# Layer 0 linear attention: the normaliser applied to the mapped queries, and one folded matrix for the layer

**Trace summary.** One profiled execution on the slowest core, in us unless ns is written; L12 is line 12 of the kernel. 1 busy time (PEld: TensorE's weight loads), 2 busy tenths in 40 slices (PEclk: granted clock), 3 DMA queues, 4 the chain that ended last, 5 costly groups with the idle time before them and its releaser, 6 DMA issues. The chain is left out here.

```text
span 5102.4 us, 82034 instructions
## 1 busy us (share of the span) xinstructions
PE 4615.7 (90%) x23801; PEld 3976.8 (78%) x23804; DVE 3014.8 (59%) x9491; ACT 922.4 (18%) x1891; POOL 2693.6 (53%) x2741
## 2 busy tenths in 40 slices
PE   7898667899999999999999889999999999999997
PEld 6687656778888888888888777878888888888786
DVE  6979954467677777767777444343434444444442
ACT  0000011112212212221221021222222222222222
POOL 4656513266665666666563465555554555554530
PEclk9969999899999999999999999999999999999998
DMA  3000014133333333333332433333232333333320
GB/s 87 1 1 1 1 39 120 37 112 104 105 102 100 105 101 103 101 102 102 101 106 74 135 103 92 93 91 95 89 96 86 96 88 92 90 93 91 93 71 8
DMA packets 208069, 421.43 MB, mean 83 GB/s; under 512 B 63809, under 2 KB 124385, under 8 KB 207713
## 3 DMA queue, kind: packets, MB, share of 16 engines
q0 software_dynamic: 115200, 314.73, 21.8%
q1 hardware_dynamic: 85169, 77.10, 4.9%
q10 hardware_dynamic: 7344, 26.12, 1.5%
HBM read 372.46 MB, written 45.31 MB: 82 GB/s over the span
## 5 line engine op out<-in xcount | busy, mean ns | idle before, releaser
L1773 POOL DMA_INDIRECT gather_region<-table,idx_stage x2400 | 2296.9, 957 | 1583.8 <-PE ps L1850 717.2
L1850 PE MATMUL ps<-gather_region,acc 128*125 128x257 f32 (+1 forms) x4800 | 1214.6, 397 | 82.8 <-DVE acc L1804 76.8
L1850 PEld LDWEIGHTS ps<-gather_region,acc 128*125 128x125 f32 x4800 | 922.3, 196 | 243.6 <-DVE acc L1804 88.7
L2637 PE MATMUL ps<-work,acc 128*128 128x250 f32 x4000 | 905.7, 375 | 4.4 <-ACT work L2485 4.4
L1804 DVE TENSOR_SCALAR acc<-iota_free,gather_region 128x125 f32<-128x125 f32 x2416 | 678.8, 358 | 306.3 <-PE ps L1850 160.7
L2637 PEld LDWEIGHTS ps<-work,acc 128*128 128x128 f32 x4000 | 747.5, 190 | 87.7 <-ACT work L2485 3.9
L2400 DVE SCALAR_TENSOR_TENSOR x_res<-ps,work,x_res 125x256 f32 (+1 forms) x700 | 303.7, 475 | 638.6 <-PE ps L273 636.3
L2485 ACT ACTIVATE work<-ps,col_bias 128x250 f32<-128x250 f32 x1000 | 414.4, 466 | 1404.0 <-PE ps L2637 1403.5
L273 PE MATMUL ps<-acc,work 128*125 128x256 f32 x2800 | 660.8, 379 | 0.0
L273 PEld LDWEIGHTS ps<-acc,work 128*125 128x125 f32 x2800 | 525.5, 188 | 75.1
L647 PEld LDWEIGHTS ps<-gather_region,acc 128*100 128x100 f32 x3990 | 440.2, 189 | 134.8 <-DVE gather_region L485 127.3
(11 more groups left out here) (304 smaller groups left out, 3926.6 us busy)
## 6 DMA issues: line engine op xcount, KB each, us to landing
gather_region<-table,idx_stage POOLq DMA_INDIRECT x2400, 2.8
window_blocks<-gather_region SPq DMA_DIRECT2D x102, 250.0 KB, 2.1
gather_region<-window_blocks ACTq DMA_DIRECT2D x51, 500.0 KB, 4.1
table<-work SPq DMA_DIRECT2D x50, 250.0 KB
x_res<-in_x SPq DMA_DIRECT2D x5, 1250.0 KB
acc<-table SPq DMA_DIRECT2D x25, 250.0 KB
out<-x_res SPq DMA_DIRECT2D x25, 250.0 KB
acc<-in_L_ffn_expert_w SPq DMA_DIRECT2D x3, 1536.0 KB
```

The lines of the kernel that those rows point to most:

```text
L1773: nc.gpsimd.indirect_dma_start(out=m.long_rows[:, n % LONG, 0:D], out_offset=None, in_=m.table[layer], in_offset=bass.IndirectOffsetOnAxis ...
L1850: nc.tensor.matmul(m.ps[0:T, 6 + k, 0:width], m.long_hot[:, slot % RINGS * PRODUCTS + j, :], m.long_rows[:, n % LONG, 0:width], start=n % ...
L2637: last = nc.tensor.matmul(ps[:, bank, o * GN:(o + 1) * GN], w[:, at + e, h, o * P:(o + 1) * P], of[:, h, :], start=h == 0, stop=h == 1)
```

**Old kernel.**

- time, median of 3 runs: 5103.34 us (5099.82 to 5106.95)
- the profiled execution's own time: 5104.09 us
- its span in the profile: 5102.4 us
- PE busy: 4615.7 us, 90% of the span
- DVE busy: 3014.8 us, 59%
- ACT busy: 922.4 us, 18%
- POOL busy: 2693.6 us, 53%
- from 2000 to 2300 us, in the loop of layer 0: PE, DVE, POOL busy: 284.91, 214.15, 185.29 of 300 us
- 25 executions of L1096 (`o_vector`), first and last start: 1033.7 and 2766.6 us

**Task.**

```python
q = feature_map(xn @ wq + bq)              # elu + 1, 8 heads of 32 channels
k = feature_map(xn @ wk + bk)
v = xn @ wv + bv
kv = einsum('blhd,blhe->bhde', k, v)       # 32 x 32 for each head, one for the whole graph
k_sum = k.sum(axis=1)
qkv = einsum('blhd,bhde->blhe', q, kv)
normalizer = einsum('blhd,bhd->blh', q, k_sum) + 1e-06
x = x + (qkv / normalizer[..., None]).reshape(b, l, 256) @ wo + bo
```

**Modification.** The normaliser divides one value for each head and node, and `kvd` mixes channels only inside a head, so the mapped queries can be divided instead of the product. `norm_vector` now multiplies `qf` by the reciprocal and leaves `oT`. `o_tensor` and `o_vector` are gone. `kvd` and the output weights become one matrix, once, in the lead-in: `fold_tensor` transposes `kvd` and multiplies it with the weights, `fold_scalar` copies both results, the second over `m.w[:, 4]`. In the loop `y_tensor` moves from step 7 to step 6, and `y_vector` from behind the last slot of a turn to place n == 8, ahead of the wait for the last expert result.

```diff
     def q_vector(dve, g):
...
-        dve.wait_ge(s["o"], g)
+        dve.wait_ge(s["oT"], g)
...
     def norm_vector(dve, g):
         dve.wait_ge(s["norm"], g + 1)
         chain.link(nc.vector.tensor_scalar(rn, halves(3), 1e-6, None, ALU.add))
         nc.vector.reciprocal(rn, rn).then_inc(s["rn"], 1)
-
-    def o_vector(dve, g):
-        dve.wait_ge(s["o"], g + 1)
         dve.wait_ge(s["rn"], g + 1)
-        nc.vector.tensor_tensor(oT, halves(3), rn, ALU.mult).then_inc(s["oT"], 1)
+        nc.vector.tensor_tensor(oT, qf, rn, ALU.mult).then_inc(s["oT"], 1)
...
+    def fold_scalar(act, part):
+
+        act.wait_ge(s["kvo"], part + 1)
+        to = kvd if part == 0 else m.w[:, 4, :, :]
+        nc.scalar.copy(to, ps[:, 4, 0:to.shape[1] * to.shape[2]].rearrange("p (h e) -> p h e", h=2)).then_inc(s["kvo_sb"], 1)
...
-    def o_tensor(pe, g):
-        pe.wait_ge(s["rn"], g + 1)
+    def fold_tensor(pe, part):
+
+        if part == 0:
+            pe.wait_ge(s["diag"], 4)
+        else:
+            pe.wait_ge(s["kvo_sb"], 1)
         for h in range(2):
-            last = nc.tensor.matmul(ps[:, 3, h * GN:(h + 1) * GN], kvd[:, h, :], qf[:, h, :], start=True, stop=True)
-        last.then_inc(s["o"], 1)
+            if part == 0:
+                last = nc.tensor.transpose(ps[:, 4, h * P:(h + 1) * P], kvd[:, h, :], m.ident[:, :])
+            else:
+                last = nc.tensor.matmul(ps[:, 4, h * D:(h + 1) * D], kvd[:, h, :], m.w[:, 4, h, :], start=True, stop=True)
+        last.then_inc(s["kvo"], 1)

     def y_tensor(pe, g):
         pe.wait_ge(s["oT"], g + 1)
+        pe.wait_ge(s["kvo_sb"], 2)
...
     # experts, vector(dve), turn(g)
-                    elif n == 7:
-                        beside["o_vector"](dve, g + 2)
+                    elif n == 8:
+                        beside["y_vector"](dve, g + 2, g * 2 + 5)
...
             for n in at_end:
                 slot(n)
-            if beside and fed:
-                beside["y_vector"](dve, g + 2, g * 2 + 5)
...
     # experts, scalar(act) and tensor(pe), lead-in
+                if n in (SLOTS + 2, SLOTS + 3):
+                    beside["fold_scalar"](act, n - SLOTS - 2)
...
+                if n in (SLOTS + 2, SLOTS + 3):
+                    beside["fold_tensor"](pe, n - SLOTS - 2)
...
     # experts, tensor(pe), turn(g)
                     elif step == 4:
                         beside["norm_tensor"](pe, g + 2)
                     elif step == 6:
-                        beside["o_tensor"](pe, g + 2)
-                    elif step == 7:
                         beside["y_tensor"](pe, g + 2)
```

More of the change, by code:

```diff
@@ L1188, in mix0_beside @@
             "diag_vector": diag_vector, "xn_vector": xn_vector, "q_vector": q_vector, "qf_vector": qf_vector,
-            "norm_vector": norm_vector, "o_vector": o_vector, "y_vector": y_vector, "rows_scalar": rows_scalar,
+            "norm_vector": norm_vector, "fold_scalar": fold_scalar, "y_vector": y_vector, "rows_scalar": rows_scalar,
             "exp_scalar": exp_scalar, "xT_scalar": xT_scalar, "q_scalar": q_scalar, "start_tensor": start_tensor,
             "rows_tensor": rows_tensor, "kv_tensor": kv_tensor, "sum_tensor": sum_tensor, "turn_tensor": turn_tensor,
-            "q_tensor": q_tensor, "norm_tensor": norm_tensor, "o_tensor": o_tensor, "y_tensor": y_tensor}
+            "q_tensor": q_tensor, "norm_tensor": norm_tensor, "fold_tensor": fold_tensor, "y_tensor": y_tensor}
 def mix1(nc, m, s, chain):
@@ L2297, in along @@
                         beside["norm_vector"](dve, g)
-                    if k == 3:
-                        beside["o_vector"](dve, g)
                     if k == 4:
@@ L2617, in along @@
                         beside["norm_tensor"](pe, g)
-                    if k == 3:
-                        beside["o_tensor"](pe, g)
                     if k == 4:
@@ L2812, in gps_kernel @@
                                                       "chunk_tile_out chunk_tile_in edges_placed scatter_staged scattered0 scattered1").split()}
-        beside_marks = {**mix0_marks, "norm": whole_marks["counted"], "rn": whole_marks["totalled"], "qmax": whole_marks["edges_placed"]}
+        beside_marks = {**mix0_marks, "norm": whole_marks["counted"], "rn": whole_marks["totalled"], "qmax": whole_marks["edges_placed"],
+                        "kvo": mix0_marks["o"], "kvo_sb": whole_marks["zero_set"]}
         one, two = m.long_chain, m.short_chain
```

**After the run.** Run time went down by 1.7%.

The changed kernel takes 5018.27 us (median of 4 runs, 5001.73 to 5022.19) against 5101.72 us for the kernel before, measured beside it (4 runs): a ratio of 0.9833, 95% interval 0.981 to 0.9855. The profiled execution took 5017.97 us, its span is 5016.2 us.

A forecast was written before the change was run, and what follows sets the result against it. Layer 0's loop was taken as bound by PE, idling at two places VectorE ends. 1.1 + 1.0 - 0.65 + 1.4 = 2.85 us a turn, 66 us over 23 turns, plus 10 us for the clock: 5028 us, range 4998 to 5062.

The forecast's parts named there:

- The matmuls of `o_tensor`, 1.1 us a turn: Layer 0's loop, each of 23 turns: these matmuls go, saving 1.1 us of PE.
- The wait before the output matmuls, 1.0 us gone and 0.65 us new: Each turn: PE's 1.0 us wait for `o_vector` goes; a wait of 0.6 to 0.7 us for the multiplication comes.
- `y_vector` out of the chain, 1.4 us a turn: Turn's end: two additions of about 0.7 us leave VectorE's chain, so PE's 2.8 us wait should fall by 1.4.
- The clock, counted with 10 us of at most 39: Behind the turn-start wait: granted clock 0.55 for 3.5 us may stay high, up to 39 us; a quarter, 10 us, counted.
- The reason for counting only a quarter of it: VectorE, nearly saturated up to the reciprocal, may keep the clock's gain as a longer wait at the output matmuls.
- The fold in the lead-in, 2 to 4 us: Lead-in, once: folding costs 2 to 4 us, about what the lead-in's two groups save.
- The way to the slower side: PE's gain becomes waits for VectorE; the multiplication delays its list 0.67 us a turn: 15 us more, 5119 us; slower 0.03.

**Why the prediction was right.**

The forecast was 5028 us, from 66 us for four terms in each of 23 turns and 10 us for the clock. The kernel got faster by 83 us (5101.72 to 5018.27 us), and the loop of layer 0 holds 84.5 us in the two traces. The main cause is that PE lost less time at the start of a turn, where it waits for the one-hot matrices at the end of a VectorE chain: the wait there fell from 58.5 to 29.7 us, and the matmuls behind it ran at a granted clock of 1.00, where it had been 0.51 to 0.70 over the next 3.5 us in 18 of 21 turns; that is worth about 28 us. Together they are 57 of the 84.5 us, and the missing matmuls of `o_tensor` are 24 us of the rest. Moving `y_vector` out of the chain brings nearly those 57 us by itself: with that move alone the loop was 55.8 us shorter. It is not the only way to them: the fold alone, with `y_vector` left in the chain, brought 12 us of the wait and about 22 us by the clock.

- **The matmuls of `o_tensor`, 1.1 us a turn: right.** The changed kernel's PE is busy 24.0 us less in the loop than a kernel with `y_vector` moved alone, which has the same clock (1605.6 against 1629.6 us); 23 turns of 1.1 us are 25.
- **The wait before the output matmuls, 1.0 us gone and 0.65 us new: the new wait was too small.** It is 0.90 us a turn (20.6 us in 23 turns, 22.9 before). The multiplication takes 0.68 us as expected, but PE was there before the reciprocal had ended and waits for the end of that as well. The term is worth 0.1 us a turn and not 0.35.
- **`y_vector` out of the chain, 1.4 us a turn: right, a little large.** The wait fell from 2.8 to 1.4 us a turn, 28.8 us in the loop, since it stands in 21 turns and not in 23. The additions cost nothing at their new place: VectorE still waits 2.11 us for PE behind them. The chain as it was told lacked its longest member, a pause of 2.9 us a turn ahead of the router (below).
- **The clock, counted with 10 us of at most 39: the mis-sized term.** It gave about 28 us. The most was also a little less than 39 us: 3.5 us at 0.55 lose 1.6 us, and 21 turns have the wait, which makes 33 us. With `y_vector` moved alone, PE executes the same matmuls as before and is busy 28.7 us less. With the old wait filled by five unused matmuls a turn, and nothing else changed, the loop gets 26.8 us shorter although PE does more. So in the kernel before the idle stretch brought the clock down from the upper of its two levels (2.4 GHz) towards the lower one (1.2 GHz): 0.55 was granted for 3.5 us behind a wait of 2.84 us, 1.00 behind one of 1.38 us. The Trainium skill's page "TensorE: Matmul & The Clock Gate" (section "Loop structure matters more than you think") says that the loop nest decides whether matmuls stay at the high clock; the traces agree: with one call moved in the loop and the same matmuls, the loop was granted 1.00 in place of 0.98.
- **The reason for counting only a quarter of it failed.** It was that VectorE might keep the gain as a longer wait before the output matmuls. That wait did not grow; it is 0.1 us shorter.
- **The fold in the lead-in, 2 to 4 us, about what two groups save:** borne out. The first turn began at 1079.8 us against 1069.5, but 9.9 of these 10.3 us lie ahead of any changed code. From the masking of `kvd`, which is the same in both, to the first turn it took 58.2 us against 57.8, and 56.4 us in a kernel with the same fold and `y_vector` late.
- **The way to the slower side,** VectorE's list delayed by the multiplication with nothing won back, did not occur.

That the total came within 10 us of the forecast is in part luck: the clock was counted 18 us too low, while the wait before the output matmuls (6 us) and the moved additions (3 us) were counted too high.

What the prediction did not see is that the two halves of the change share their gain. With the fold and `y_vector` at its old place the kernel took 5025.97 us, where I had expected 5074, and can't be told from the changed kernel by its total time; with `y_vector` moved and no fold it took 5049.98 us. In the loop that is 62.0 and 55.8 us, together 117.8, while both give 84.5. Most of the clock's 28 us is in each of them, and so are 12 us of the wait: in the kernel with the fold alone the wait fell to 2.2 us, VectorE's pause at the loop's end being 0.46 us a turn shorter, and the clock stayed high in nearly all turns. Why the clock holds there is open: two attempts to put that wait back to 2.8 us with the fold in place, each by one more VectorE operation of 0.67 us, lengthened it only to 2.3 and 2.4 us. The wait's length in a single turn does not settle it: the low clock followed a wait of 2.35 us in the kernel before (the eight matmul records behind it took 3.46 us, against 2.0 at the high clock), and did not follow one of 2.91 us with the fold, `y_vector` late and an operation more.

Nor did it see why the wait stands in 21 turns. Turns 1 to 22 are one hardware loop on VectorE (`dve.Fori`), the others are written out, and the wait stands in just the 21 turns that begin with this loop's jump back. Turn 1 has the same chain ahead of it but no jump. In all eight kernels it began without a pause of VectorE, and PE did not wait for the one-hots there, also in the five that have all of `y_vector` in the chain. So the additions made PE wait only on top of the pause at the jump, as far as this one turn shows. A loop without the jump was not run.

**What to carry to other kernels.**

Read the granted clock right behind a wait of TensorE before pricing the wait: here, with `y_vector` moved alone, 27 us of waiting taken away at the turn's start brought 29 us of matmul speed with it, and matmuls that do nothing, put into the wait, made the kernel faster. Two parts of a change that both shorten such a wait don't add up, so take the clock's share once. An operation on the engine that others wait for was free here where that engine stood idle for them. At the end of its chain it may cost or not: the two additions together cost 1.3 us a turn there, the second of them alone nothing. Where a wait comes back in every turn of a loop, look whether it stands behind a jump back.

**What the runs showed of the hardware.**

- VectorE pauses at its loop's jump back, with nothing waited for in the profile, for 1.9 to 2.9 us a turn, and the pause changes with the program: 60.6 us in 21 turns before, 51.0 with the fold and the same operations at the turn's end, 40.0 with one operation of 0.67 us more there, 47.0 with one of the two late additions moved and 59.8 with both moved. So an operation at the end of such a loop may cost much less than it takes, and leaving one out may bring nothing. In the kernel before, turn 1 begins without a jump (first two lines); the other two are the jump ahead of the turn at 2038.81 us (count, duration in ns, start):

```profile
1143.97 0.17 DVE L2316 COPY work<-ps 125x16 f32<-125x16 f32 x1
1146.04 1.85 PE L2637 MATMUL ps<-work,acc 128*128 128x250 f32 x8
...
L2422 DVEq COMPARE_BRANCH  x1: 63/63/63, 2035.2 to 2035.2; - x1
L2422 DVEq FUSED_REGOPS  x1: 51/51/51, 2038.7 to 2038.7; - x1
```

- From the start of that branch to the router's copy it is 3.0 to 3.5 us in the mean of each of the eight kernels, whatever stands at the turn's end. VectorE's last operation runs meanwhile: it ended 0.61 us behind the branch's start in the kernel before and 1.20 us behind it with the operation of 0.67 us more, so that operation ran inside the time of the jump and shortened the pause. What the time of the jump is spent on, and why it is 3.5 us in one kernel and 3.0 in another, was not found out.
- The Trainium skill's page "Advanced Engine Details and Errata" (section "Control Flow Timing") gives about 108 ns for a compare-and-branch. The record of the branch here is 63 ns, and the next record of VectorE starts 3.5 us after it, so the branch alone does not explain the pause.
- The same code took 2280.3 to 2299.8 us behind the loop in eight profiled kernels. Differences of 10 us in the total are no evidence on a change here, while this wait repeats: the wait for `o_vector` was 22.9 us in the kernel before, in the one with `y_vector` moved, in the one with half of it moved and in the one with the wait filled. How closely a loop's length repeats in one kernel is not shown, as each kernel was profiled once.
